# Pair scoring: two more member rows through the ring, five members through weights scaled eight quads at once

**Profile.** The page is one execution under the profiler, slowest core; times in us unless marked ns, Lnnn a source line. Parts: engine busy times, 40 slices in busy tenths (PEclk is TensorE's granted clock), DMA queues, the critical chain, the costliest instruction groups (busy, mean ns, idle before and its releaser), DMA issues.

```text
span 819.7 us, 54661 instructions
## 1 busy us (share of the span) xinstructions
PE 747.5 (91%) x24008; PEld 470.4 (57%) x24008; DVE 795.6 (97%) x558; ACT 705.5 (86%) x2573; POOL 754.8 (92%) x336
## 2 busy tenths in 40 slices
PE   3889899999999999999999999999999999999995
PEld 1545555555555655665665665665665665665652
DVE  6999999999999999999999999999999999999995
ACT  4688898898898898898898898898898898898993
POOL 7788999999999999999999999999999999999993
PEclk9999999999999999999999999999999999999998
DMA  3222222122122122122122122122222125322112
GB/s 46 39 36 40 35 43 37 33 45 38 35 42 38 33 44 38 35 43 38 32 45 38 34 43 38 33 44 38 35 42 38 33 43 172 70 42 38 34 27 54
DMA packets 21019, 34.92 MB, mean 43 GB/s; under 512 B 13116, under 2 KB 13360, under 8 KB 20992
## 3 DMA queue, kind: packets, MB, share of 16 engines
q0 software_dynamic: 9216, 25.37, 18.9%
q1 hardware_dynamic: 11776, 9.19, 3.7%
HBM read 29.99 MB, written 4.48 MB: 42 GB/s over the span
## 4 chain that ended last, share of the span: by engine, by line
DVE 69%; PE 18%; issue 12%; SPq 1%; DMA 0%; DVEq 0%; ACT 0%
DVE pairs L410 45%; DVE scaled_w L403 23%; PE score L498 8%; PE score L509 4%; PE score L485 2%; PE members L464 2%; DMA w_all<-in_L_rec_W_dram 0%; PE members L491 0%; SPq L222 0%; SPq L223 0%; DVEq L178 0%; ACT all_gates L604 0%; PE members L548 0%; DVE gate_w L392 0%; PE members L560 0%
## 5 line engine op out<-in xcount | busy, mean ns | idle before, releaser
L305 POOL TENSOR_TENSOR pairs<-ringed 128x2184 f32<-128x2184 f32 (+2 forms) x128 | 561.2, 4385 | 9.4 <-PE score L498 6.8
L410 DVE TENSOR_TENSOR pairs<-members,ringed 128x3120 f32<-128x3120 f32 (+3 forms) x256 | 534.8, 2129 | 0.0
L586 ACT ACTIVATE pairs<-ringed 128x40 f32<-128x40 f32 (+1 forms) x2048 | 461.2, 326 | 0.0
L498 PE MATMUL score<-pairs,weights 128*32 128x376 f32 (+1 forms) x6144 | 395.6, 397 | 48.6 <-DVE pairs L410 48.4
L498 PEld LDWEIGHTS score<-pairs,weights 128*32 128x32 f32 x6144 | 153.9, 109 | 210.9 <-issue 151.7
L403 DVE TENSOR_TENSOR scaled_w<-members,weights 128x896 f32<-128x896 f32 x256 | 266.0, 1079 | 7.7 <-PE score L498 7.0
L509 PEld LDWEIGHTS score<-ringed,scaled_w 128*32 128x32 f32 x14336 | 187.7, 110 | 61.1 <-issue 52.7
L287 POOL DMA_INDIRECT gathered<-in_table_dram,person_idx x186 | 180.9, 973 | 38.2 <-issue 35.8
L616 ACT ACTIVATE hidden<-score,bias 128x1128 f32<-128x1128 f32 x127 | 152.9, 1204 | 62.2 <-PE score L498 62.1
L509 PE MATMUL score<-ringed,scaled_w 128*32 128x45 f32 (+3 forms) x14336 | 198.0, 204 | 2.8 <-issue 1.9
L464 PE MATMUL members<-ident,gathered 128*128 128x128 f32 (+1 forms) x512 | 128.3, 302 | 3.0 <-DMA gathered<-in_table_dram,soon_idx 2.9
(11 more groups left out here) (70 smaller groups left out, 33.8 us busy)
## 6 DMA issues: line engine op xcount, KB each, us to landing
gate_rows<-gates SPq DMA_DIRECT2D x372, 5.9 KB
gathered<-in_table_dram,person_idx POOLq DMA_INDIRECT x186, 3.6
sum_rows<-hidden SPq DMA_DIRECT2D x124, 17.6 KB
all_gates<-gate_rows SPq DMA_DIRECT2D x1, 1692.0 KB, 8.8
all_sums<-sum_rows SPq DMA_DIRECT2D x1, 1692.0 KB, 13.4
all_gates<-gate_rows SPq DMA_DIRECT2D x1, 493.5 KB, 5.1
all_sums<-sum_rows SPq DMA_DIRECT2D x1, 493.5 KB, 5.9
last_sums<-hidden SPq DMA_DIRECT2D x12, 5.9 KB
```

Of the source, the lines that this page charges most:

```text
L305: nc.gpsimd.tensor_tensor(rows_of(q % 2, k0, ROWS + 1 - k0), repeated(ringed[:, q, :, LEAD:G], ROWS + 1 - k0), ring_from(q, k0, ROWS + 1 - ...
L410: nc.vector.tensor_tensor(rows_of(q % 2, k0, nk), repeated(here[:, :, LEAD:G], nk), ring_from(q, k0, nk), ALU.mult).then_inc(done, 1)
L498: last = nc.tensor.matmul(score[CT * t:CT * (t + 1), q % 2, s, 0:width], weights[:, c, :], pairs[:, q % 2, c, t, s * SEG:s * SEG + width], ...
L586: last = nc.scalar.activation(pairs[:, q % 2, c, t, col:col + G - 1 - a], ringed[:, q, u, a + 1:G], ACT.Copy, scale=ringed[:, q, u, a:a + 1])
```

**Old kernel.**

| | before |
|---|---|
| median of three runs | 819.75 us (819.74 to 827.95) |
| profiled execution | 821.4 us, span 819.7 us |
| VectorE busy | 795.6 us (97%) |
| GpSimd busy | 754.8 us (92%) |
| TensorE matmul busy | 747.5 us (91%) |
| ScalarE busy | 705.5 us (86%) |
| VectorE's work on the quads, start to end | 11.66 us to 801.5 us |
| granted TensorE clock, 20 us to 800 us | 1.00 |

**Task.**

```python
B, G, D, HID = (512, 48, 256, 30)
first = jnp.sum(first_embed[group][..., 0], axis=1)
v = person_embed[group]
iu, ju = np.triu_indices(G, k=1)
e = v[:, iu, :] * v[:, ju, :]
h = jax.nn.sigmoid(jnp.einsum('bpd,dh->bph', e, W1) + b1)
a = jax.nn.sigmoid(jnp.einsum('bph,ho->bpo', h, W2) + b2)[..., 0]
a_hat = jax.nn.softmax(a, axis=1)
second = jnp.einsum('bpd,bp,d->b', e, a_hat, p)
return jax.nn.sigmoid(first + second) * 2.0 - 1.0
```

**Change tried.** Members 0 to 4 are scored by scaled weights, and the ring grows to 43 members with 21 shifts. VectorE makes 16 of these (15 or 14 in the last four quads), GpSimd the other 5. ScalarE no longer makes pairs. Instead it makes the scaled weights, for a block of eight quads at once and a block ahead: one activation for each of the 31 weight columns and 2 halves of D, 160 wide (5 members of 32 groups), 62 in a block. For this, GpSimd gathers these members once more, in two extra gathers a block, TensorE transposes them in four pieces, and ScalarE copies each. For the first block, VectorE makes 31 of the 62. The score of a quad now lies in two banks 452 wide, and a third bank of its own holds the 225 pairs of the five members, with a tanh of its own. The gates are made quad by quad and read once in four quads. `hidden` has two slots instead of four. No hardware loop is left: each engine's program is written out for all 128 quads. Some constants are loaded from ScalarE's queue.

```diff
-    XH = 7
-    HEADS = 2
-    LEAD = XH + HEADS
-    RN = G - LEAD
+    XH = 5
+    RN = G - XH
     ROWS = (RN - 1) // 2
-    HALF = RN // 2 if RN % 2 == 0 else 0
-    HALF_AT = ROWS * RN
-    HEADS_AT = HALF_AT + HALF
-    X_AT = HEADS_AT + sum(G - 1 - XH - a for a in range(HEADS))
+    RINGED = ROWS * RN
+    BANK = (RINGED + 1) // 2
+    MEMBER = sum(G - 1 - a for a in range(XH))
     RING = G + ROWS
...
+    BLOCK = 8
+    BLOCKS = QUADS // BLOCK
+    BG = BLOCK * QB
+    HEAD_ROWS = XH * BG
+    HEAD_TILES = ((0, P), (P, HEAD_ROWS))
+    HEAD_PIECES = tuple((c, j) for c in range(CH) for j in range(2))
+    SCALINGS = CH * (1 + HID)
+    ROWS_FIRST = -(-BANK // RN)
+    ROWS_DVE = 16
+    ROWS_DVE_LAST = (15, 15, 15, 14)
...
+    def scalings_until(quad):
+
+        block, at = divmod(quad, BLOCK)
+        begin = 2 if block == 0 else 0
+        return 0 if at < begin else SCALINGS * (at + 1 - begin) // (BLOCK - begin)
+
+    def heads_with(quad):
+
+        block, at = divmod(quad, BLOCK)
+        half = BLOCK // 2
+        if at >= half and block + 2 < BLOCKS:
+            return (block + 2,) + HEAD_PIECES[at - half]
+        if block == 0 and at < half:
+            return (1,) + HEAD_PIECES[at]
+        return None
 
...
+        heads_rows = sb("heads_rows", [P, 2, 2, D + 2])
+        heads = sb("heads", [P, 2, CH, HEAD_ROWS])
+        ringed = sb("ringed", [P, STEP, U, RING])
+        pairs = sb("pairs", [P, 2, CH, QB, 2 * BANK])
+        scaled = sb("scaled", [P, 2, CH * HEAD_ROWS * CT])
+        scaled_w = scaled[:, :, :].rearrange("p b (c r h) -> p b c r h", c=CH, h=CT)
+        hidden = sb("hidden", [P, 2, MEMBER + 2 * BANK])
...
         members = psum("members", [P, 2, 512])
-        score = psum("score", [P, 2, SEGS, 512])
-        gates_of = score[:, 0, 0:PQ, SEG:SEG + QUARTER]
-        last_gates_of = members[0:TAIL, 0, P:P + SEG]
+        score = psum("score", [P, 2, 2, 512])
+        by_member = psum("by_member", [P, 512])
+        gates_of = psum("gates_of", [P, 512])
...
-        def steps(eng, body):
-            body(0)
-            with eng.Fori(1, STEPS - 1) as n:
-                body(n)
-            body(STEPS - 1)
-
...
+                def gather_heads(block, j):
+
+                    rows = HEAD_TILES[j][1] - HEAD_TILES[j][0]
+                    nc.gpsimd.indirect_dma_start(
+                        heads_rows[0:rows, block % 2, j, :], None, table[:, :],
+                        bass.IndirectOffsetOnAxis(ap=heads_idx[0:rows, j, block:block + 1], axis=0)
+                    ).then_inc(s_gath_heads[block % 2], 16)
+
+                def multiply(quad):
                     pool.wait_ge(s_ringed, quad + 1)
                     if quad >= 2:
                         pool.wait_ge(s_score, quad - 1)
-                    k0 = rows_dve(n, q) + 1
-                    nc.gpsimd.tensor_tensor(rows_of(q % 2, k0, ROWS + 1 - k0),
-                                            repeated(ringed[:, q, :, LEAD:G], ROWS + 1 - k0),
-                                            ring_from(q, k0, ROWS + 1 - k0), ALU.mult).then_inc(s_epool, 1)
+                    k0 = rows_dve(quad) + 1
+                    nc.gpsimd.tensor_tensor(rows_of(quad, k0, ROWS + 1 - k0),
+                                            repeated(ringed[:, quad % STEP, :, XH:G], ROWS + 1 - k0),
+                                            ring_from(quad, k0, ROWS + 1 - k0), ALU.mult).then_inc(s_epool, 1)
 
...
+                gather_even(0)
+                pool.wait_ge(s_heads_idx, 1)
+                gather_heads(0, 0)
+                gather_heads(0, 1)
+                gather_odd(0)
+                multiply(0)
+                gather_even(1)
+                gather_odd(1)
+                gather_heads(1, 0)
+                gather_heads(1, 1)
+                multiply(1)
+                pool.wait_ge(s_idx, 1)
+                gather_even(2)
+                pool.wait_ge(s_later_idx, 1)
+                pool.wait_ge(s_heads0, 1)
+                for quad in range(2, QUADS):
+                    block, at = divmod(quad, BLOCK)
+                    multiply(quad)
+                    o = (quad + 1) // 2 + 1
+                    if o < OCTS:
+                        (gather_even if quad % 2 else gather_odd)(o)
+                    if at in (2, 3) and block + 2 < BLOCKS:
+                        gather_heads(block + 2, at - 2)
...
-                def step(n):
-                    for q in range(STEP_QUADS):
-                        dve.wait_ge(s_ringed, quads_to(n, q))
-                        if not (is_first(n) and q < 2):
-                            dve.wait_ge(s_score, quads_to(n, q - 2))
-                        here = members[:, q % 2, 0:U * G].rearrange("p (u i) -> p u i", i=G)
-                        for c in range(CH):
-                            head = here[:, c * QB:(c + 1) * QB, 0:XH]
-                            nc.vector.tensor_tensor(
-                                scaled_w[:, q % 2, c, :, :, :],
-                                bass.AP(head.tensor, head.offset, list(head.ap) + [[0, CT]]),
-                                bass.AP(weights[:, c, :].tensor, weights[:, c, :].offset,
-                                        [weights[:, c, :].ap[0], [0, QB], [0, XH], [1, CT]]), ALU.mult)
-                        for k0, nk, done in ((1, ROWS_FIRST, s_first_seg),
-                                             (1 + ROWS_FIRST, rows_dve(n, q) - ROWS_FIRST, s_edve)):
-                            nc.vector.tensor_tensor(rows_of(q % 2, k0, nk), repeated(here[:, :, LEAD:G], nk),
-                                                    ring_from(q, k0, nk), ALU.mult).then_inc(done, 1)
-
-                dve.wait_ge(s_scaled, 1)
-                steps(dve, step)
-
...
+                def products(quad):
+                    dve.wait_ge(s_ringed, quad + 1)
+                    if quad >= 2:
+                        dve.wait_ge(s_score, quad - 1)
+                    here = members[:, quad % 2, 0:U * G].rearrange("p (u i) -> p u i", i=G)
+                    for k0, nk, done in ((1, ROWS_FIRST, s_first_rows),
+                                         (1 + ROWS_FIRST, rows_dve(quad) - ROWS_FIRST, s_edve)):
+                        nc.vector.tensor_tensor(rows_of(quad, k0, nk), repeated(here[:, :, XH:G], nk),
+                                                ring_from(quad, k0, nk), ALU.mult).then_inc(done, 1)
+
+                products(0)
+                dve.wait_ge(s_raw_later, 16 * XH)
+                head_indices(2, BLOCKS).then_inc(s_later_idx, 1)
+                dve.wait_ge(s_heads_copied, 1)
+                for h in range(1 + HID):
+                    last = nc.vector.tensor_scalar(scaled_w[:, 0, 0, :, h], heads[:, 0, 0, :], weights[:, 0, h:h + 1], None,
+                                                   ALU.mult)
+                last.then_inc(s_scaled0, 1)
+                for quad in range(1, QUADS):
+                    products(quad)
+
...
+                def transpose_heads(block, c, j, col):
+                    rows = HEAD_TILES[j][1] - HEAD_TILES[j][0]
+                    return nc.tensor.transpose(by_member[:, col:col + rows], heads_rows[0:rows, block % 2, j, c * P:(c + 1) * P],
+                                               ident[0:rows, 0:rows])
+
+                def make_scores(quad, s):
+                    for c in range(CH):
+                        for t in range(QB):
+                            last = nc.tensor.matmul(score[CT * t:CT * (t + 1), quad % 2, s, 0:BANK], weights[:, c, :],
+                                                    pairs[:, quad % 2, c, t, s * BANK:(s + 1) * BANK],
+                                                    start=(c == 0), stop=(c == CH - 1))
+                    return last
+
+                def make_member_scores(quad):
+
+                    block, at = divmod(quad, BLOCK)
+                    col = 0
+                    for a in range(XH):
+                        for c in range(CH):
+                            for t in range(QB):
+                                last = nc.tensor.matmul(by_member[CT * t:CT * (t + 1), col:col + G - 1 - a],
+                                                        scaled_w[:, block % 2, c, a * BG + QB * at + t, :],
+                                                        ringed[:, quad % STEP, c * QB + t, a + 1:G],
+                                                        start=(c == 0), stop=(c == CH - 1))
+                        col += G - 1 - a
+                    return last
+
+                def make_gates(quad):
+                    at = quad % STEP * QUARTER
+                    for s in range(SEGS):
+                        for j in range(QB):
+                            pair = s * SEG + j * QUARTER
+                            nc.tensor.matmul(gates_of[CT * j:CT * (j + 1), at:at + QUARTER], gate_w[:, s, :],
+                                             hidden[:, quad % 2, pair:pair + QUARTER], start=(s == 0), stop=(s == SEGS - 1))
```

(206 more changed lines are left out.)

301 lines of the change are left out of this document (112 added, 189 removed).

**Outcome.** The kernel now needs 4.4% less time.

The kernel after takes 786.2 us (median of four runs, 784.3 to 787.2) against 820.6 us: a ratio of 0.956, with a 95% interval of 0.950 to 0.962. Faster, by 34 us where 17 were forecast.

What follows compares the result with a forecast made beforehand. The prediction took VectorE to bound the kernel, GpSimd and TensorE close behind; third quad at 31.5 us, 126 quads of 6.0 (756) less 2, and a tail of about 18 gave 803 us, range 784 to 830.

Steps and rivals of the forecast that it cites:

- The pitch by VectorE's work: VectorE's two product shapes, 4.09 and 1.94 us less about 0.16 of overlap, make 5.87 us a quad.
- The start: Before the third quad, 31 small scalings on VectorE and 31 on ScalarE: about 7 us later, 31.5 instead of 24.4 us.
- the surcharge for the written-out program: TensorE's issue gaps, about 2 us in four written-out quads, half counted: pitch set at 6.0 us.
- TensorE was priced: TensorE's work a quad, fewer member scores but wider ring scores: about 5.7 us in all.
- The tail: The stretch behind VectorE's products at the end of the kernel: stays about 18 us.
- The way to slower: TensorE's issue gaps in full or ScalarE's strided writes at double cost: pitch 6.25 us or more, 835 us; slower by over 1%: 0.18.
- ScalarE's scalings: On ScalarE, 7.75 scalings a quad at some 0.32 us each, 2.5 us, if the strided output costs nothing.

**Why the direction was right and the size was half.**

The main cause of the gain is a shorter quad: 6.17 us became 5.86, over 126 quads 39 us. It became shorter because VectorE, GpSimd and TensorE, full or nearly so at the old pace, each got less to do. VectorE lost two scalings of 1.08 us each a quad and got 16 shifts of a wider ring for about 12; its products now take 4.09 and 1.93 us and follow each other almost without a gap. That VectorE sets the new pace is shown by giving it one shift more: 828.3 us in one run, 42 us slower, as 344 elements at 1.04 ns in 124 quads ask.

But its work alone would not have done it. With the scaling left out of the old kernel in all but two quads, VectorE had 262 us less to do and the time was 819.5 us, unchanged: GpSimd had been full as well (from 100 to 740 us it waited 1.7 us for another engine), and TensorE filled up to 98%. The forecast took the old kernel as bound by VectorE with GpSimd and TensorE close behind; GpSimd was not behind. The change pays because they shrink too. GpSimd's product falls from 4.5 us for the common shape to 3.6. ScalarE's 16 activations a quad, 3.6 us, give way to 7 or 8 that take 2.6 to 3.0 us with their strided output. On TensorE the member-score matmuls a quad fall from 112 to 80.

What this gave TensorE is seen where VectorE does not hold it up: in the old kernel without the scaling and in the new one with two shifts less on VectorE. From 100 to 740 us, counted from the start of one kind of matmul to the start of the next, a quad took 1.88 us of member scores there and 1.11 here, 2.79 and 3.10 us of ring scores, 1.47 and 1.65 us of everything else: 6.14 and 5.86 us together. That each engine's relief was needed is read from these traces; no run took GpSimd's or TensorE's back alone.

**The pitch by VectorE's work was right.** The forecast had 5.87 us a quad from the two product shapes; 5.86 was measured.

**The start was right.** Forecast: VectorE's third quad at 31.5 us; measured: 31.3. The 31 scalings that VectorE makes for the first block took 6.8 us.

**The step that failed is the surcharge for the written-out program.** The forecast took the 1.65 us that TensorE stood on issue in the written-out first step, counted 2 us for every four quads, let half of that through, and set the pitch at 6.0 us. That overprices the 126 quads by 16 us, of the 17 us between the forecast 803 and the measured 786. In the kernel after, TensorE's member-score matmuls stood 5.6 us on issue in the whole run, 0.04 us a quad, most of it in gaps under 0.4 us that come once in eight quads and do not follow a packet of code. The pitch stayed at VectorE's 5.86.

The worry itself was no phantom. The old kernel with nothing changed but its loops written out took 901.9 us, 81 more (ratio 1.089, interval 1.078 to 1.101), with 82 us of issue gaps on TensorE's short matmuls, 44 us at half the clock behind such gaps, and 3.10 MB of its code fetched instead of 0.28. That is 0.64 us of gaps a quad, where the forecast counted 0.5 in full: its reading of the first step was good for the old order of instructions. The 1.65 us gap itself ended 1.3 us after a packet of code had arrived, as the 57 gaps of the written-out kernel did. Moving the 112 short member-score matmuls away from the 48 short gate matmuls, which follow them in every second quad, cut these gaps to 23 us and the time to 842.3 us, with the same code. So the gaps come where short matmuls stand in long rows: each takes 10 to 18 ns of TensorE's time, start to start, but brings a weight load and a matmul as code. The changed kernel has rows of 80 and 24 and a quarter less code (17,928 matmuls against 24,008, 2.31 MB). A surcharge read from the old order did not carry over to the new one.

Whether the shorter rows or the smaller code keep the new order free is open. With gates and member scores joined to a row of 104 it took 787.0 us, no slower. A row of 160 with that amount of code, or the new order with a loop, was not tried.

**TensorE was priced a little low.** The forecast gave it 5.7 us without the surcharge. With VectorE relieved of two shifts the new kernel still took 783.5 us, and VectorE waited 74 us more for scores. So TensorE's own pace, small delays included, is about 5.84 us: (781.8 us of that run's span, less 31.3 for the start and 14.5 for the tail) over 126. VectorE and TensorE meet at the same pitch. Whether the 0.14 us above the 5.7 has to do with the written-out program is not shown; issue gaps make up 0.05 us a quad of it at most.

**The tail was carried over unchanged.** It stood in the sum as 18 us and came out at 14.5. In the timelines the exponential and the product of the late rows, 1.1 and 1.3 us long, stood behind the last tanh before and stand ahead of or beside it after; from that tanh to the end it was 10.4 us and is 7.3. That the order is the reason is read from the timelines, not isolated by a run. These 3.5 us hardly show in the comparison with the forecast: it was added up to a span, and the median of 786.2 lies 2.3 us above the profiled span of 783.9.

The way to slower did not come: issue gaps in full and a double price of ScalarE's strided writes. ScalarE's scalings took 0.37 us each instead of the estimated 0.32, far from its limit at 83% busy.

**What to carry to other kernels.**

Where several engines stand within a few per cent, take work off one and ask which is next: here 262 us less on VectorE gave nothing by itself, and one shift more, in the kernel after, cost 42 us. Before a loop is written out, look at TensorE's runs of short matmuls: put wide matmuls between them, and count the code. Where a profile calls a gap "issue", look at what ends it: here some ended behind a product of VectorE and some behind a packet of code. A cost of issue read from one order of instructions is a property of that order; when the change alters the order, its price needs its own bound and belongs in the range rather than in the middle of the forecast.

**What the runs showed of the hardware.**

Writing out the loops of the old kernel cost 81 us on 821, although the work stayed the same. TensorE's code came in packets of 16 KB (3.10 MB in 189), 1.5 of them a quad, and TensorE stood still within rows of short matmuls for up to 2.1 us at a time, until 1.2 to 1.6 us after a packet's arrival. Behind eleven of these gaps its granted clock fell from 2.4 to 1.2 GHz. With the loop of four quads 17 packets came in the whole run and none between 100 and 740 us: a taken branch brought no new code.

The Trainium skill, "Runtime: NRT & Kernel Launch", section "Instruction fetch mechanics", says that code is fetched ahead in blocks of 16 KiB, that crossing a block is mostly hidden, and that branches are a reason to write loops out. The block size agrees with the packets here, 16.4 KB each. That crossing is mostly hidden agrees with the kernel after (141 packets, 5.6 us of gaps) and not with the old order written out (189 packets, 82 us). On loops this case measured the opposite, 820.9 us with them and 901.9 without, and the measurement decides. The same section gives TensorE 128 KiB for code, more than the other engines; the loop of four quads, 1,500 matmuls and weight loads and so an estimated 96 KB at the 64 bytes that its 256 instructions a block imply, would fit, and the 17 packets bear that out.
